# Adding the causal mask of the diagonal block by a matmul in place of a VectorE add, in a fused attention and FFN layer

## The diff under test

The addition of the mask to the first 128 columns of a chunk's scores leaves VectorE. In its place, the accumulation of these columns gets a last matmul: the 128x128 identity as weights, the mask as the moving operand, added to the scores in PSUM. The identity is a new input; mask and identity are held in bf16 and loaded with a cast by the GpSimd queue, where the mask was loaded in float32 by the SyncE queue. The maximum (L469) waits for the matmuls of its chunk directly. TensorE waits for both loads ahead of the first chunk.

```diff
-    mask_s = sb(left, "mask_s", [128, 128], F32, "left")
+    mask_s = sb(left, "mask_s", [128, 128], BF16, "left")
+    ident_s = sb(left, "ident_s", [128, 128], BF16, "left")
...
-    _score6 = lambda jc: [("mask", jc), ("max", jc), ("ebias", jc), ("Rt", jc),
+    _score6 = lambda jc: [("max", jc), ("ebias", jc), ("Rt", jc),
                           ("screcip", jc), ("scale", jc)]
...
             g.dma_start(out=bk_s[:, :], in_=bkT_h).then_inc(sLb, 16)
+            g.dma_start(out=mask_s[:, :], in_=mask_h).then_inc(sLsm, 16)
+            g.dma_start(out=ident_s[:, :], in_=ident_h).then_inc(sLsm, 16)
...
-        @block.sync
-        def _(s):
-            s.dma_start(out=mask_s[:, :], in_=mask_h).then_inc(sLsm, 16)
...
         def _(v):
-            v.wait_ge(sLsm, 16)
             v.wait_ge(sBv, 16)
...
             t.wait_ge(sV, V_QKV)
+            t.wait_ge(sLsm, 32)
...
-                            start=(kc == 0), stop=(kc == NDC - 1))
+                            start=(kc == 0), stop=(kc == NDC - 1 and soff > 0))
+                    if soff == 0:
+
+                        ins = t.matmul(ps[:, boff:boff + 128], ident_s[:, :], mask_s[:, :],
+                                       start=False, stop=True)
                 ins.then_inc(sT, 1)
...
-                if kind == "mask":
+                if kind == "max":
                     jc = i
                     boff = SPLACE[jc][0] * 512
                     v.wait_ge(sT, T_chunk(JCO_POS[jc]))
-                    v.tensor_tensor(ps[:, boff:boff + 128], ps[:, boff:boff + 128],
-                                    mask_s[:, :], ALU.add).then_inc(sV, 1)
-                elif kind == "max":
-                    jc = i
-                    boff = SPLACE[jc][0] * 512
-                    v.wait_ge(sV, rv[("mask", jc)])
                     v.tensor_reduce(negmax_s[:, jc:jc + 1], ps[:, boff:boff + CW[jc]],
```

More of the change, by code:

```diff
@@ L51, in build_nc @@
     mask_h = nc.dram_tensor("mask", [128, 128], F32, kind="ExternalInput").ap()
+    ident_h = nc.dram_tensor("ident", [128, 128], F32, kind="ExternalInput").ap()
     z_h = nc.dram_tensor("z", [T, D], F32, kind="ExternalOutput").ap()
@@ L834, in _host_layout @@
         "boutr": np.ascontiguousarray(bout.reshape(1, D)),
+        "ident": np.eye(128, dtype=f32),
         "mask": np.ascontiguousarray(
```

## The computation

```python
# per core: x is [T, D] = [2048, 1024]
q, k, v = x @ Wq + bq, x @ Wk + bk, x @ Wv + bv
logits = q @ k.T                                    # [i, j]
logits = where(triu(ones, k=1), -inf, logits)       # j > i is masked
probs  = softmax(logits, axis=0) / sqrt(1024)       # over the queries i
a = layernorm(x + (x + probs @ v))
s = a @ Win + bin_                                  # [T, 64]
h = relu(s[..., None] * W1 + b1)                    # [T, 64, 16]
g = einsum('tmh,mh->tm', h, W2) + b2
z = layernorm(a + (a + g @ Wout + bout))
```

## Baseline

| | before |
|---|---|
| time, median of 3 runs | 423.48 us |
| lowest run | 422.96 us |
| the profiled execution, its own time | 425.7 us |
| its span, slowest core (all cores) | 424.2 us (416.2 to 424.2) |
| PE busy | 329.1 us, 78% |
| VectorE busy | 177.5 us, 42% |
| ScalarE busy | 108.8 us, 26% |
| chain that ended last | PE 57%, DMA 12%, DVE 10%, ACT 9%, issue 7% |

### Profiler output for the unedited kernel

One profiled execution on the slowest core, in us unless ns is written; L12 is line 12 of the kernel. 1 busy time (PEld: TensorE's weight loads), 2 busy tenths in 40 slices (PEclk: granted clock), 3 DMA queues, 4 the chain that ended last, 5 costly groups with the idle time before them and its releaser, 6 DMA issues.

```text
span 424.2 us, 4657 instructions; the slowest of 8 cores (416.2 to 424.2 us)
## 1 busy us (share of the span) xinstructions
PE 329.1 (78%) x1624; PEld 144.4 (34%) x1624; DVE 177.5 (42%) x358; ACT 108.8 (26%) x159; POOL 13.2 (3%) x22
## 2 busy tenths in 40 slices
PE   0049699999999999997999586699997483667620
PEld 0014244444464444463444233244443120222100
DVE  0000443444333444426465536642313817675481
ACT  0000000000000000011313311746522356387971
POOL 8300000000000000000000000000000000000000
PEclk9999899999989999998889989999999556567655
DMA  6999999200000000049910000006460576013338
GB/s 82 164 163 163 159 162 155 24 2 0 2 2 0 2 0 2 0 114 321 318 44 0 1 0 2 1 2 153 95 149 1 135 150 112 2 50 148 159 132 305
DMA packets 33431, 36.81 MB, mean 87 GB/s; under 512 B 19712, under 2 KB 23936, under 8 KB 33408
## 3 DMA queue, kind: packets, MB, share of 16 engines
q1 hardware_dynamic: 23328, 25.23, 20.7%
q0 software_dynamic: 10080, 11.28, 19.0%
HBM read 31.02 MB, written 12.58 MB: 103 GB/s over the span
## 4 chain that ended last, share of the span: by engine, by line
PE 57%; DMA 12%; DVE 10%; ACT 9%; issue 7%; POOL 1%; DVEq 0%; ACTq 0%; SPq 0%; POOLq 0%
PE ps L296 17%; PE ps L324 13%; PE ps L448 12%; DMA bvb_s<-bvb 10%; PE ps L409 7%; DVE negmax_s L469 3%; ACT probsT L422 3%; PE ps L628 2%; DMA af<-abf 2%; PE ps L642 2%; PE ps L604 2%; ACT a_roll L560 1%; ACT HT L751 1%; ACT junk_s L546 1%; DVE stream L691 1%
## 5 line engine op out<-in xcount | busy, mean ns | idle before, releaser
L296 PE MATMUL ps<-wv_s,xf 128*128 128x512 bf16 x256 | 62.0, 409 | 31.1 <-DMA wv_s<-wv 27.4
L409 PE MATMUL ps<-xf,Kf 128*128 128x512 bf16 (+3 forms) x320 | 64.6, 364 | 10.9 <-ACT probsT L422 10.4
L448 PE MATMUL ps<-V_bf,probsT 128*128 128x512 bf16 x272 | 59.4, 379 | 5.7 <-DVE stream L501 5.7
L324 PE MATMUL ps<-xf,B_s 128*128 128x512 bf16 x256 | 57.1, 387 | 0.0
L346 DVE TENSOR_TENSOR V_bf<-ps,bvb_s 128x512 bf16<-128x512 f32 x32 | 21.4, 688 | 72.5 <-DMA bvb_s<-bvb 47.9
L422 ACT ACT_TABLE_LOAD x1 | 1.3, 1283 | 188.3 <-DVE ebias_s L475 188.3
L296 PEld LDWEIGHTS ps<-wv_s,xf 128*128 128x128 bf16 x256 | 26.4, 104 | 66.2 <-issue 43.6
L409 PEld LDWEIGHTS ps<-xf,Kf 128*128 128x128 bf16 x320 | 30.7, 101 | 44.7 <-issue 20.8
L448 PEld LDWEIGHTS ps<-V_bf,probsT 128*128 128x128 bf16 x272 | 26.3, 98 | 38.3 <-issue 7.3
L366 DVE TENSOR_SCALAR Kf<-ps,w_s 128x512 bf16<-128x512 f32 x32 | 24.0, 750 | 33.4 <-PE ps L324 33.4
L324 PEld LDWEIGHTS ps<-xf,B_s 128*128 128x128 bf16 x256 | 25.4, 99 | 31.3 <-issue 2.4
(11 more groups left out here) (77 smaller groups left out, 192.9 us busy)
## 6 DMA issues: line engine op xcount, KB each, us to landing
stream<-x SPq DMA_DIRECT2D x1, 8192.0 KB, 32.0
z<-stream SPq DMA_DIRECT2D x16, 512.0 KB, 4.2
xf<-xt POOLq DMA_DIRECT2D x4, 1024.0 KB, 32.5
abf<-a_roll SPq DMA_DIRECT2D x16, 256.0 KB, 2.1
wv_s<-wv POOLq DMA_DIRECT2D x1, 2048.0 KB, 24.5
wkT_s<-wkT POOLq DMA_DIRECT2D x1, 2048.0 KB, 54.1
wqT_s<-wqT POOLq DMA_DIRECT2D x1, 2048.0 KB, 66.2
bvb_s<-bvb POOLq DMA_DIRECT2D x1, 256.0 KB, 41.6
```

The costliest lines, as they stand in the source:

```text
L296: ins = t.matmul(ps[:, bank * 512:(bank + 1) * 512], lhsT, rhs, start=(kc == 0), stop=(kc == NDC - 1))
L324: ins = t.matmul(ps[:, bank * 512:(bank + 1) * 512], B_s[:, kc * D + oc * 128: kc * D + oc * 128 + 128], xf[:, kc * T + nt * 512: kc * T + ...
L409: ins = t.matmul(ps[:, boff + soff: boff + soff + sw], Kf[:, kc * T + jc * 128: kc * T + jc * 128 + 128], xf[:, kc * T + jc * 128 + soff: ...
L448: ins = t.matmul(ps[:, boff + vt * 512: boff + vt * 512 + 512], probsT[:, COFF[jc] + (it - jc) * 128: COFF[jc] + (it - jc) * 128 + 128], V ...
```

## On the chip

The kernel now needs 0.77% less time.

| | before | after |
|---|---|---|
| time, median | 423.27 us | 419.84 us |
| ratio after / before, 95% interval | | 0.9923 (0.9903 to 0.9942) |
| span of the slowest core, profiled execution | 424.2 us | 417.3 us |
| spans of the 8 cores | 416.2 to 424.2 us | 412.1 to 417.3 us |
| PE busy / VectorE busy | 329.1 / 177.5 us | 324.5 / 172.9 us |

The kernel is 3.4 us faster, 0.8%. VectorE's busy time fell by 4.6 us, which is the 16 adds of 0.29 us.

A forecast was written before the change was run, and what follows sets the result against it. The prediction took the score stage as bound mostly by VectorE and ScalarE passing chunks to and fro, with TensorE waiting. Terms: 423.5 - 5.2 (removed adds) + 0.4 (added matmuls) = 418.7 us, range 415.8 to 422.0.

The forecast's parts named there:

- 13 removed adds of 0.40 us each: Score stage: mask adds of chunks 12 to 15 and 3 to 11 lie on VectorE's chain; removing them saves 5.2 us.
- the matmuls would be cheap: Score stage, TensorE: each added 128-column matmul costs 0.055 us, perhaps 0.1 with the identity's load exposed.
- the adds of chunks 0, 1 and 2 were hidden behind TensorE: Score stage: the chain runs through 21.34 us of TensorE at chunks 1 to 3, so these three masks count nothing.
- only five matmuls of 0.06 to 0.1 us would come back: Score stage: of 16 added matmuls only those of chunks 12, 1, 2, 3 and 8 lie on the path, 0.3 to 0.5 us.
- the shift would carry through to the end: Behind the score stage: the read starts from VectorE's last chunks and shifts whole, and the FFN follows it.
- the clock could turn the change into a loss: TensorE's clock: one more 10.6 us slice of matmul work pulled from 0.9 to 0.5 costs 8 us, about 427 us.

The follow-up runs named there:

- its base: The kernel before with the four transposing loads ahead of the FFN made plain loads of as many bytes; 421.94 us, 0.9966 of the kernel before.

## Looking back

### Why the prediction was right, and where its terms were not

The forecast was 418.7 us, 4.8 us faster: 13 removed adds of 0.40 us each, less 0.3 to 0.5 us for the added matmuls. Measured were 419.84 us, 3.4 us faster (2.5 to 4.1 by the interval). The time lies in the range, but short of the forecast gain, and two of its terms were wrong in opposite directions.

**The main cause is the removed adds on VectorE.** With the adds taken out and nothing in their place the kernel ran 6.1 us faster; with each add done twice, 7.7 us slower than its base. VectorE takes the chunks strictly one after another, and each add holds back the next maximum by 0.40 us: 0.29 us of running and 0.1 us until the next instruction starts.

**That the matmuls would be cheap: right where the adds stay.** With all 16 matmuls added and the adds kept, the mean span of the cores grew by 0.25 us. Where TensorE sets the pace, at chunks 1 to 3 once the adds are gone, the distance from one chunk's maximum to the next was 6.15, 6.11 and 5.68 us with the matmul and 6.09, 6.06 and 5.62 without any masking: 0.06 us for each matmul, as forecast from 26,624 columns in 11.51 us. The Trainium skill, "TensorE: Matmul & The Clock Gate", "Wait — 56ns, not 53.3ns?", gives about 56 ns between warm matmuls of 128 columns; this agrees.

**That the adds of chunks 0, 1 and 2 were hidden behind TensorE: wrong.** It was read from the chain of one core, core 3, whose clock was at 0.81 and 0.50 for 11 of the 21 us that the chain put down to TensorE. On core 6, with the full clock there, VectorE goes through them without a wait. With the matmul for these three chunks alone the kernel ran 0.8 us faster, where none was forecast. Inside the stage, the span of the scores and their softmax, removing the adds is worth 5.9 us, not 5.2: the 13 counted adds gave 5.0, the other three 0.9 (0.41, 0.37 and 0.13 for chunks 0, 1 and 2, since TensorE takes over the pace from chunk 1 on).

**That only five matmuls of 0.06 to 0.1 us would come back: too little.** Between the kernel with the matmuls and the one with no masking the stage differs by 0.9 us on the two cores compared chunk by chunk, and by 0.6 us between the quickest core of each, not by 0.3 to 0.5. Of that, 0.17 us is the matmuls of chunks 1 to 3. Another 0.34 us is pauses of VectorE ahead of single instructions of chunks 13 and 10, on every core, with TensorE not involved, such as these of the changed kernel (the idle time in brackets is 0.10 us elsewhere):
```profile
190.73 0.35 DVE L488 TENSOR_SCALAR probsT<-probsT,R_s 128x512 bf16<-128x512 bf16 x1 [0.48 <-DVE R_s L484]
...
250.85 0.16 DVE L484 RECIPROCAL R_s<-R_s 128x1 f32<-128x1 f32 x1 [0.46 <-DVE R_s L479]
```
What causes the pauses was not tried. The rest is chunk 8, where the clock stays down longer on some cores than on others. On cores not slowed at chunk 1 the stage is 4.6 us shorter between the first and the last maximum, and 0.2 us ahead of the first (from the bias constants to the first maximum the shortest case is 2.78 us in the kernel before and 2.54 us in the changed one with plain loads): 4.8 us. That this is the forecast's 5.2 - 0.4 = 4.8 is luck: one error hid the other.

**That the shift would carry through to the end: the step that failed.** The forecast let the read of V and the FFN follow the score stage whole. This is the reason for 3.4 us in place of 4.8. Two things take some back.
- The time is not the span. It stood 1.56 us above the span of the slowest core in the kernel before (1.49 to 1.61 in 37 executions), and 2.32 us in the changed one (2.15 to 2.41 in 4). That is 0.75 us that no instruction in the trace accounts for. It is a property of the program, not of the loads: the kernel with the matmul for three chunks has both new loads and 1.54 us, the one with no masking has neither and 1.90 us. Its cause stays open.
- What follows the read took 96.0 to 97.8 us (mean of the cores) in the four kernels that keep the add for 13 chunks or more, once each, 97.0 us on average, and 97.2 to 98.1 us, 97.6 us on average, in the four that keep three or none. That is 0.6 us back, but one core differs from another by up to 4 us there, and each kernel was profiled once, so it may be chance: not shown.

How much the part behind the read varies from core to core, the kernel before shows. Two windows of it, 35 to 45 us into that part, first core 6 (95.4 us for the whole of it), then core 3 (99.5 us); the columns are us, busy time and instructions of PE, PEld, DVE, ACT and POOL, then granted clock, DMA share and GB/s:
```profile
356.00:361.00 5.00, 3.43 (x8) 1.24 (x8) 3.25 (x8) 2.72 (x4) 0.00 (x0) 0.61 0.00 0
361.00:366.00 5.00, 4.12 (x13) 1.51 (x14) 4.05 (x8) 2.48 (x5) 0.00 (x0) 0.73 0.01 2
```
```profile
360.00:365.00 5.00, 2.77 (x8) 1.00 (x8) 4.66 (x10) 1.70 (x4) 0.00 (x0) 0.50 0.00 0
365.00:370.00 5.00, 3.90 (x10) 1.13 (x8) 2.05 (x4) 1.02 (x1) 0.00 (x0) 0.50 0.02 3
```
Core 6 got 0.61 and 0.73 of the clock and did 21 matmuls in 10 us, core 3 stayed at 0.50 and did 18. The changed kernel has the same spread (95.1 us on core 6, 99.4 us on core 0, the other cores in between). Since the slowest of 8 cores counts, a kernel nearly always pays for one of the slower ones, and nothing here shows that the change touches this.

**That the clock could turn the change into a loss: it did not.** It helped a little. Four kernels keep the adds of chunks 12 to 15, and there 12 of 32 cores were slowed at chunk 1. On ten of them the clock fell to 0.50 for some 3.4 us, after TensorE had waited 2.3 to 2.5 us for the last exponential, and it cost 1.3 to 1.7 us; on two of the kernel before it was at 0.81 and cost 1.0 us. Over the 32 cores that is 0.5 us. In the four kernels without those adds the wait is 0.9 us at most, and no core of 32 was slowed at chunk 1. With the adds doubled it is 3.0 to 4.0 us, and the six cores with 3.6 us or more were slowed.

The wait does not decide it alone, since other cores of the kernels with the adds waited up to 2.4 us and kept the full clock. What tells them apart lies earlier, at the start of the score matmuls. There TensorE had paused for 0.6 to 1.1 us, after 128 matmuls of one column each in 3.3 us. Cores 2 and 6 of the kernel before, in the same columns:
```profile
184.97:187.97 3.00, 3.00 (x16) 1.57 (x17) 0.90 (x2) 0.00 (x0) 0.00 (x0) 1.00 0.70 173
```
```profile
182.13:185.13 3.00, 3.00 (x8) 1.12 (x8) 0.00 (x0) 0.00 (x0) 0.00 (x0) 0.54 0.88 269
```
Core 6 had its slow stretch here, core 2 had it at chunk 1. In the four kernels with the adds this holds without exception: the ten cores that were at 0.50 at chunk 1 had the full clock here, and the other 22 were down to 0.50 to 0.67 here. So a core "not slowed at chunk 1" had paid before the first maximum, and the core where VectorE's path is easy to read is not one that the clock left alone. Without the adds, 25 of 32 cores were slowed here and 7 at neither place. What decides which it is was not tried.

A second comparison, in which both kernels had plain loads in place of the transposing ones ahead of the FFN, gave 2.4 us. The gain of 2.4 to 3.4 us is real, and smaller than the stage's own 4.8. And not all of the change earned it: with the matmul for the 13 counted chunks alone and the add left on VectorE for chunks 0, 1 and 2, the kernel took 418.68 us, 5.1 us less than the kernel before beside it.

### What to carry to other kernels

A small VectorE instruction in a strictly serial loop over chunks costs its running time and the handover (0.40 us for an add that runs 0.29 us); moved onto an engine with slack, where it costs 0.06 us, it pays nearly in full as long as VectorE still sets the pace. Before counting which of them are on the chain, look at the same stretch on several cores with the granted clock beside it: one core's chain can put a stretch down to TensorE only because that core was slowed there. Do not book a stage's gain as the kernel's: ask what the slowest core does afterwards, and compare times, not spans.

### What the runs showed of the hardware

- A wait of TensorE of 2.3 to 2.5 us ahead of a dense stretch was followed by half its clock for some 3.4 us on some cores and not on others (2.43 us, then 0.52 of the clock from 200.2 to 203.6 us on core 2 of the kernel before; 2.12 us, then 1.00 on core 6). After the waits of 4.3 to 6.4 us ahead of chunk 8 the first 3 us ran at 0.50 to 0.64 on all 72 profiled cores. But a short pause is not safe by itself: 0.78 us, behind 128 matmuls of one column, was followed by 0.54 on core 6, where 0.56 us on core 2 was followed by 1.00. The Trainium skill, "TensorE: Matmul & The Clock Gate", "What's actually happening", knows two clocks, 1.2 and 2.4 GHz, with idleness leading to the lower one. The levels agree with these rows: 0.52 is a stretch almost wholly at 1.2 GHz.
- One profiled execution in nine, that of the kernel before, also had stretches at 0.81 of the clock, on cores 0 to 5 (core 4 from 196.2 to 211.2 us). It was the one that the rows of the prediction came from.
- The time outside the slowest core's span is nearly constant for a program (within 0.13 us in six of nine, up to 0.7 us apart in the others) and differs between nearly equal programs: 1.54 us to 2.5 us.
- The part behind the read took 95.4 us on core 6 and 99.5 us on core 3 of the kernel before, in the same execution, and the clock differed with it (0.61 and 0.73 in the two windows of core 6, 0.50 in those of core 3).
